# Expert gate and up product of a mixture-of-experts layer with the weights stationary and the gathered tokens moving

**Profile.** The page is one execution under the profiler, slowest core; times in us unless marked ns, Lnnn a source line. Parts: engine busy times, 40 slices in busy tenths (PEclk is TensorE's granted clock), DMA queues, the critical chain, the costliest instruction groups (busy, mean ns, idle before and its releaser), DMA issues.

```text
span 1144.8 us, 31527 instructions
## 1 busy us (share of the span) xinstructions
PE 1057.1 (92%) x13144; PEld 807.9 (71%) x13144; DVE 850.2 (74%) x1472; ACT 709.3 (62%) x754; POOL 139.5 (12%) x179
## 2 busy tenths in 40 slices
PE   5886899999999999997889999999999999998997
PEld 4443899999999999963466766565656665655775
DVE  5544999999999999966878756666666666663564
ACT  3524999999999999945533045665655656653100
POOL 4000000000000000010100112212221222211640
PEclk9988899999999999998989999999999999998999
DMA  9912112132131113138672237776766767677751
GB/s 251 106 11 94 54 56 76 40 76 76 40 73 43 56 60 76 40 66 242 147 229 75 73 121 219 223 234 216 236 226 229 236 222 238 220 218 236 217 177 38
DMA packets 97869, 159.28 MB, mean 139 GB/s; under 512 B 38720, under 2 KB 38720, under 8 KB 95680
## 3 DMA queue, kind: packets, MB, share of 16 engines
q1 hardware_dynamic: 89520, 133.88, 36.7%
q0 software_dynamic: 8224, 23.60, 10.1%
HBM read 140.55 MB, written 21.10 MB: 141 GB/s over the span
## 4 chain that ended last, share of the span: by engine, by line
PE 54%; DVE 14%; ACT 14%; issue 5%; DMA 2%; SPq 0%; DVEq 0%; ACTq 0%
PE p_gate_up L1379 19%; ACT over L653 9%; PE p_expert_gate_up L1379 9%; PE p_down L1403 8%; PE p_expert_down L1379 5%; PE acc_later L849 5%; PE acc_later L852 3%; DVE own L755 3%; DVE pick L772 2%; PE p_y L964 2%; PE acc_first L849 1%; DVE pick L777 1%; PE p_x_turned L1413 1%; DMA xn_rows<-rows 1%; ACT gu L1499 1%
## 5 line engine op out<-in xcount | busy, mean ns | idle before, releaser
L653 ACT ACTIVATE over<-a_row,neg_b 128x2048 int8<-128x2048 f32 x172 | 331.8, 1997 | 0.0
L1379 PE MATMUL p_gate_up<-x_parts,w_shared_parts 128*128 128x256 f16 (+1 forms) x2112 | 249.5, 276 | 2.3 <-issue 2.2
L1379 PEld LDWEIGHTS p_gate_up<-x_parts,w_shared_parts 128*128 128x128 f16 x2112 | 207.4, 99 | 41.1 <-issue 3.0
L849 PE MATMUL acc_later<-g,pick 128*128 128x132 f16 x2560 | 234.5, 221 | 1.4 <-DVE pick L772 1.4
L852 PE MATMUL acc_later<-g,mask 128*128 128x66 f16 x2560 | 234.1, 196 | 0.0
L849 PEld LDWEIGHTS acc_later<-g,pick 128*128 128x128 fp8e4 x2560 | 232.2, 98 | 1.6 <-DVE pick L772 1.6
L852 PEld LDWEIGHTS acc_later<-g,mask 128*128 128x128 fp8e4 x2560 | 232.2, 98 | 0.0
L849 PE MATMUL acc_first<-g,pick 128*128 128x132 f16 x1536 | 147.5, 223 | 16.6 <-DVE pick L772 15.5
L849 PEld LDWEIGHTS acc_first<-g,pick 128*128 128x128 fp8e4 x1536 | 141.8, 100 | 19.8 <-issue 12.4
L1537 ACT ACTIVATE silu<-p_gate_up 128x256 f32<-128x256 f32 x88 | 33.9, 385 | 185.3 <-PE p_gate_up L1379 185.3
L852 PE MATMUL acc_first<-g,mask 128*128 128x66 f16 x1536 | 146.6, 198 | 0.0
(11 more groups left out here) (204 smaller groups left out, 1351.5 us busy)
## 6 DMA issues: line engine op xcount, KB each, us to landing
w_raw<-in_w_gate_up SPq DMA_DIRECT2D x43, 1024.0 KB, 6.0
w_raw<-in_w_down SPq DMA_DIRECT2D x42, 512.0 KB, 4.7
a_row<-a_rows SPq DMA_DIRECT2D x16, 1024.0 KB, 4.7
y_rows<-y_out SPq DMA_DIRECT2D x40, 256.0 KB, 5.9
w_raw<-in_w_shared SPq DMA_DIRECT2D x11, 768.0 KB, 5.5
x<-in_x SPq DMA_DIRECT2D x8, 1024.0 KB, 7.7
mask<-in_adj_t POOLq DMA_DIRECT2D x16, 256.0 KB, 20.8
xn_rows<-rows SPq DMA_DIRECT2D x16, 256.0 KB, 2.8
```

Source lines behind the costliest of these rows:

```text
L653: act.activation(over[o % OVER][:], a_row[h % 2][:], ACT.Sign, scale=-1.0, bias=keep["neg_b"][:, h * T + j:h * T + j + 1]).then_inc(over_r ...
L849: of_pick = pe.matmul(out, pick[j % RING][:, t * P:(t + 1) * P].bitcast(F8), operands[:, j, 0:2 * GW], start=(j == 0 and r == 0), stop=Fal ...
L1379: mm = pe.matmul(out_ap, lhs(a, c), rhs(b, c), start=(n == 0), stop=(n == 3 * count - 1))
```

**Timings so far.**

| | before |
|---|---|
| median time of three runs | 1142.3 us |
| the profiled execution: its own time | 1146.57 us |
| the profiled execution: span | 1144.8 us |
| TensorE matmuls busy | 1057.1 us (92%), 13144 instructions |
| VectorE busy | 850.2 us (74%) |
| ScalarE busy | 709.3 us (62%) |
| GpSimd busy | 139.5 us (12%) |
| mean granted TensorE clock | 0.977 of full speed |
| matmuls `p_expert_gate_up<-gu,xg_t` | 480, 110.1 us |

**Task.**

```python
def _L0_ffn_ref(layer_input, gate_w, w_gate_up, w_down, shared_w_gate, shared_w_up, shared_w_down, shared_gate_w):
    # HIDDEN = 512, MOE_FF = 256, SHARED_FF = 1408, NUM_EXPERTS = 16, TOP_K = 2
    x = layer_input.reshape(-1, D)
    shared = jax.nn.silu(x @ shared_w_gate.T) * (x @ shared_w_up.T) @ shared_w_down.T
    shared = shared * jax.nn.sigmoid(x @ shared_gate_w.T)
    logits = x @ gate_w.T
    probs = jax.nn.softmax(logits.astype(jnp.float32), axis=-1)
    rw, sel = jax.lax.top_k(probs, TOP_K)
    ...
    gu = jnp.einsum('nd,edf->nef', x, w_gate_up)
    g, h = jnp.split(gu, 2, axis=-1)
    h = jax.nn.silu(g) * h
    expert_out = jnp.einsum('nef,efd,ne->nd', h, w_down, combine)
    out = expert_out + shared
```

**Modification.** The gate and up product is made in four pieces of 128 columns of PSUM. In each the weights (`gu16`) are the stationary side and the 128 gathered tokens (`xg_t`) the moving side. The result has the hidden units on the partitions and the tokens along the row: columns 0 to 255 hold the two halves of the gate, 256 to 511 those of the up part, so that ScalarE's and VectorE's operations on it keep their shapes. The activations (`e_parts`) are then the stationary side of the down product as they are. The four transposes of a slot, ScalarE's copy behind them and their buffers are gone, and the down product waits for VectorE's last operation directly.

```diff
-    e_parts_t = sb("e_parts_t", [P, 2, FE // P, P], F16)
...
-    p_at = ps("p_act_turned", [P, 1024], F16)
...
-            three(p_egu[:], KC, lambda a, c: xg_t[:, a, c, :], lambda b, c: gu16[:, b, c, :])\
-                .then_inc(e_gated, 1)
-
-        def turn_act(s, q):
+            for n in range(2 * FE // P):
+                cols = slice(n * P, (n + 1) * P)
+                mm = three(p_egu[:, cols], KC, lambda a, c: gu16[:, a, c, cols], lambda b, c: xg_t[:, b, c, :])
+            mm.then_inc(e_gated, 1)
+
+        def expert_down(s, q):
             pe.wait_ge(e_low_ready, s + 1)
-            wait_from(pe, e_act_t_ready, s)
-            n = FE // P
-            for r in range(2):
-                for c in range(n):
-                    tr = pe.transpose(p_at[:, (r * n + c) * P:(r * n + c + 1) * P],
-                                      e_parts[q][:, r, c * P:(c + 1) * P], ident16[:])
-            tr.then_inc(e_act_turned, 1)
-
-        def expert_down(s):
-            pe.wait_ge(e_act_t_ready, s + 1)
             pe.wait_ge(dn_low, s + 1)
             wait_from(pe, y_ready, s)
-            three(p_y[:], FE // P, lambda a, c: e_parts_t[:, a, c, :], lambda b, c: dn16[:, b, c, :])\
+            three(p_y[:], FE // P, lambda a, c: e_parts[q][:, a, c * P:(c + 1) * P], lambda b, c: dn16[:, b, c, :])\
                 .then_inc(e_downed, 1)
...
-                if r == 1 and real(s - 1, used):
-                    turn_act(s - 1, (k + 1) % 2)
...
                 if r == 2 and real(s - 1, used):
-                    expert_down(s - 1)
+                    expert_down(s - 1, (k + 1) % 2)
...
-                if r == 1 and real(s - 1, used):
-                    act.wait_ge(e_act_turned, s)
-                    wait_from(act, e_downed, s - 1)
-                    act.activation(e_parts_t[:].rearrange("p r c m -> p (r c m)"), p_at[:, 0:2 * FE],
-                                   ACT.Copy).then_inc(e_act_t_ready, 1)
...
             up = p_egu[:, FE:2 * FE]
             dve.wait_ge(e_silu_ready, s + 1)
             wait_from(dve, e_low_ready, s)
-            wait_from(dve, e_act_turned, s - 1)
+            wait_from(dve, e_downed, s - 1)
```

More of the change, by code:

```diff
@@ L1195, in feed_forward @@
     e_high_ready, e_low_ready = sem("e_high_ready"), sem("e_low_ready")
-    e_act_turned, e_act_t_ready = sem("e_act_turned"), sem("e_act_t_ready")
     e_downed, y_ready, y_saved = sem("e_downed"), sem("y_ready"), [sem(f"y_saved{q}") for q in range(2)]
```

**Outcome.** About level: a run takes 0.41% less time than it did.

The change makes the kernel faster by 0.4%: 1138.18 us (median of 11 runs, 1134.85 to 1140.02) against 1142.3 us, ratio 0.9959 with a 95% interval of 0.9943 to 0.9975 (the ratio is that of the means of 11 runs each). The forecast was 1126.5 us. The two profiled executions lie further apart than the medians: 1137.44 us (span 1135.7) and 1146.57 us (span 1144.8).

A forecast was written before the change was run, and what follows sets the result against it. TensorE was taken to set the pace; transposes (-9.1 us), the wait for ScalarE's copy (-12.1) and narrower matmuls (+4.4) sum to -16.8 us, with about 1 us given back: about 1126.5 us from 1142.3, range 1120 to 1138 us.

The forecast's parts named there:

- forecast gain: Whole kernel: -16.8 us in sum, about 1 us of it given back, for a time of about 1126.5 us.
- TensorE sets the pace: Where the change acts, 700 to 800 us: TensorE's matmuls busy 97.0 of 100 us, VectorE 66, ScalarE 60.
- Four transposes a slot, 9.1 us: TensorE's stream in 40 slots: four transposes removed from each, 0.23 us a slot, 9.1 us in all.
- the wait for ScalarE's copy, 12.1 us: Before the down product: TensorE's wait for ScalarE's copy of the turned activations is removed, 12.1 us in all.
- the 16.8 us of the sum: Whole kernel: removed transposes and wait against added narrow matmuls, -9.1 - 12.1 + 4.4 = -16.8 us.
- The turned tokens, expected earlier without a figure: Next product's wait for the turned tokens, 1.1 us in all: they come earlier as ScalarE loses its 0.59 us copy.
- 48 narrow matmuls cost 2.69 us where 12 wide ones cost 2.58: Gate and up product: 48 matmuls at 0.056 us replace 12 at 0.215; 0.11 us more a slot, 4.4 us in 40.
- About 1 us is given back: Slots without a shared step: TensorE reaches gate and up about when VectorE's rest of the weights is ready; about 1 us.
- Nothing else is added: The sum's only added term is the gate and up product's narrower matmuls, 4.4 us in 40 slots.
- the strongest way to a slower kernel: Gate and up product: instructions arrive too slowly, 0.068 us per matmul, 27 us more, about 1148 us; chance of slower 0.08.

**Why the prediction was wrong.**

Written out three times instead of looped, the same kernel takes 1117.71 us and has no such stall, where the kernel before written out takes 1140.95 us. The 0.4% that is left is no share of the forecast gain that came true, but a chance remainder: in the four blocks with slots a gain of 19.6 us and a loss of 18.4 us nearly cancel, the size of the loss hangs on where in the code the loop happens to begin, and most of the rest lies in the block behind the loop (48.5 against 53.6 us), where TensorE's clock fell before the change and not after it.

1. *TensorE sets the pace, so transposes and waits taken from it are time.* Right. Without its stalls a block of ten slots takes 87.4 us against 92.4 us.
2. *Four transposes a slot, 9.1 us, and the wait for ScalarE's copy, 12.1 us, go.* Right in kind, a little small. The wait's idle time is now 0.0 us. It had cost more than its 12.1 us, because a matmul's idle time is counted from the modelled end of the one before, after the pipeline. In the kernel before, the transposes at 740.22 us were followed by

```profile
742.07 1.47 PE L1379 MATMUL p_expert_down<-dn,e_parts_t 128*128 128x512 f16 x6 [1.24 <-ACT e_parts_t L1519]
```

   1.85 us after their start. In the kernel after, what follows the transposes starts 0.45 us after theirs:

```profile
751.37 0.61 PE L1410 MATMUL p_x_turned<-ident,xg 128*128 128x128 f16 x8
...
751.82 1.46 PE L1400 MATMUL p_down<-w_shared_parts,a_parts 128*128 128x512 f16 x6
...
753.11 1.46 PE L1376 MATMUL p_expert_down<-dn,e_parts 128*128 128x512 f16 x6
```

   So that wait cost 1.40 and not 1.24 us, and 12 of them 1.9 us more than was read. That is most of what lies between the 16.8 us of the sum and the 19.6 us that four blocks gained. The turned tokens, expected earlier without a figure, are still waited for by the product for 1.1 us in all.
3. *48 narrow matmuls cost 2.69 us where 12 wide ones cost 2.58.* Right: away from the jumps 48 take 2.84 us, (2.84 - 0.22) / 47 = 0.056 us each. The page "TensorE: Matmul & The Clock Gate" of the Trainium skill (Part 1: The HAM clock gate) has a gap of 56 ns at the high clock; the trace agrees.
4. *About 1 us is given back where the product would wait for VectorE's rest of the weights.* Right in kind, about half in size. The matmuls show no wait, but their weight loads do, 2.3 us in all, most of it hidden behind matmuls that still run: eight products, each right behind a down product or down step, start 0.05 to 0.10 us late, 0.5 us in all.
5. *Nothing else is added.* This step failed. The sum priced the 36 more matmuls a slot by their time in TensorE, 4.4 us in all, and left the jump back of the loop at nothing; it cost 18.4 us. The instructions were named as the strongest way to a slower kernel, but as a supply that would be too slow for every matmul (0.068 us each, a figure worked out from no row). The supply was never too slow in straight code: written out, the kernel runs its blocks at a DMA share of 0.85 without one late instruction. It is late at a jump back, and only when the body is no longer held. The kernel before jumped back without a stall, at 855.53 and 947.92 us, and moved no instruction packet from 862 to 1030 us; the kernel after moved 17.

That the number of instructions is the switch is shown on the kernel before with nothing changed but the width of this product's matmuls: at 1590 instructions in the body (two pieces) it takes 1141.93 us and stalls at no jump, at 2070 (four pieces) 1149.3 us and stalls at both. That the long stall comes from where the loop begins in its block of code is shown by 80 instructions that do nothing, put at the very start of the changed kernel: the stalls of 4.89 and 5.00 us vanish and the time is 1120.09 us. With 180 such instructions the stall is shorter, comes later, where the count of instructions puts it, and the time is 1132.68 us.

The page "Runtime: NRT & Kernel Launch" of the Trainium skill (Instruction fetch mechanics) states that TensorE's instruction memory holds 128 KiB, 2048 instructions, that it is refilled in blocks of 16 KiB, 256 instructions, one ahead, and that a taken branch whose target is not held stalls for a fetch. The packets of 16 KB and the place of the second stall agree with this. The switch lies between 1590 and 1981 instructions, so below 2048: by the count, the body of 1981 begins 37 instructions ahead of the end of a block and touches nine blocks, where 2048 instructions are eight. With 80 more instructions ahead it touches eight and is still fetched anew, 16 packets from 862 to 1030 us; that a block fetched ahead needs a place too would explain it, and no run shows it. The same section also speaks of a window of only two blocks; for TensorE the runs differ, since a body of 1590 instructions, over six blocks, came round without a packet.

Left open: why the second packet of code comes so late. Between the starts of the first and the second lie 6.4 to 7.0 us at all eight jumps of the four kernels that fetch there, though a packet itself takes about 0.9 us. It is no shorter where the DMA engines are less busy (6.8 us at a share of 0.68, 6.4 us at 0.89), but a jump without any weight transfers wasn't tried, nor was the exact length at which a body is no longer held.

**What to carry to other kernels.**

An edit that turns few wide matmuls into many narrow ones costs TensorE almost nothing in straight code, but count the instructions of the loop that holds them, weight loads included, and look at whether the instruction queue is silent inside the loop: if it was silent before, the edit may wake it, and each jump back then costs microseconds and maybe the clock. If the gain of such an edit goes missing, look in the waits for a few long ones by "issue" at equal distances, and write the loop out on that one engine: here it turned 0.4% into 2.2%. Between kernels that fetch at a jump, even the number of instructions ahead of the loop can move the time by 1.6% (1138.18 against 1120.09 us), so a difference of that size says nothing of an edit until the stalls at the jumps are compared.

**What the runs showed of the hardware that was not expected.**

A jump back costs in two parts. The first, 1.3 to 1.7 us, is there at each jump to code that is no longer held. The second is what is missing when TensorE reaches the end of the block in which the loop begins: 4.9 to 5.0 us with 37 instructions ahead of that end, 2.8 to 3.3 us with 113, none with over 200. The packets give the reason for the sizes: TensorE goes on 2.7 to 2.9 us after the start of the first packet, the second starts 6.4 to 7.0 us after the first, and where TensorE had run out it goes on 2.2 to 2.4 us after that. So some 6 to 6.5 us of work ahead of the end of the first block would hide the second part; this is an estimate from these times.

The clock fell to 0.50 in the stalls of 4.9 and 5.0 us and stayed there for up to six microseconds behind them, and TensorE ran at full speed right after the one of 3.3 us. But the length of a stall does not decide this alone. Behind the loop, the changed kernel stands for 2.28 us and goes on at full speed, and the same kernel with 80 more instructions stands for 2.22 us, and of its next 24 matmuls most run at a granted clock of 0.50 (from 1021 to 1024 us):

```profile
1038.74 2.79 PE L1376 MATMUL p_gate_up<-x_parts,w_shared_parts 128*128 128x256 f16 x24 [2.28 <-issue]
...
1020.73 4.44 PE L1378 MATMUL p_gate_up<-x_parts,w_shared_parts 128*128 128x256 f16 x24 [2.22 <-issue]
```
